# A graph network and a mixture of experts: expert tiles of two 128-row slots in place of one 256-row slot

## The chip, the cores and the metric

The kernel runs on one core of a Trainium2 chip. The metric is the device time of one execution in microseconds. It was 646.38 us, the median of 3 runs (644.43 to 646.75). A change of about 0.5% is what a measurement of this kernel can tell.

## The reference

Input `x` has 16 batches of 512 nodes with 128 features, so 8192 tokens. Two stages run one after the other:

```python
def gnn(x, adj, alpha, w, d, fc_w, fc_b):          # x is layer-normed
    h = x @ fc_w.T + fc_b
    w_eff = w * clip(d, 0, 1) @ w.T
    for _ in range(8):
        h = h + (sigmoid(alpha) * 0.5 * (adj @ h - h) + h @ w_eff - h + x) / 8
    return h

def ffn(x, router_w, w1, w2, w3):                  # 8 experts, hidden size 341
    probs = softmax(x @ router_w.T)
    gates = the two largest of probs, divided by their sum
    return sum over the two experts e of gates[e] * ((silu(x @ w1[e].T) * (x @ w3[e].T)) @ w2[e].T)

x = x + gnn(layernorm(x), ...)
x = x + ffn(layernorm(x), ...)
```

## The kernel before

**Graph stage.** The 8 steps are written as powers of the adjacency matrix, prepared once. The batches go in 8 groups of 2 (`NG`, `GB`); `body(g)` on each engine does the matmuls of group g and, between them, the router work of groups g-1 and g-2. The order of each engine's instructions is written by hand, and engines meet only at semaphores. In the bodies 0 to 2, `weights(k)` splits the expert weights W1, W3 and W2 into a high and a low f16 half: ScalarE writes the high half, VectorE the low half in one instruction (three for W2).

**Routing.** For each group VectorE picks the two experts of each token (`first_choice`, `second_choice`), computes gates (`gates`) and the row of each of the two copies in a buffer in device memory (`place`). GpSimd scatters the rows there (`group_moves`, L507). The buffer `slots` has one region per expert, cut into slots of `SLOT` = 256 rows. A slot belongs to one expert; the last slot of an expert may be filled with padding rows.

**Tables.** The expert tiles are run from a table with two numbers per tile: the first row and the expert. It is made in three parts, since slots fill up while the graph stage still runs: part 0 (tiles 0 to 39) from the first six groups, part 1 (40 to 47) from the first seven, part 2 (48 to 70) at the end. Each part is a chain of small dependent VectorE operations (`table_counts`, `table_places`, for part 2 `table_last_counts`, `table_last_places`), a transpose on TensorE (`table(part)`, L1554) and a copy (`table_copy`, L1275). Part 0 is made in the last `body`, before the last chunks of `z_lo`.

**Expert tiles.** There are `NTILES` = 71 tiles of 256 rows. For each, SP reads the row number from the table and issues one DMA transpose (L421), which brings 256 rows as a high and a low f16 half with features on partitions, and one plain DMA (L424) with gates and the output row. Loads run up to 8 tiles ahead. TensorE then does

- `early`: reads the tile's expert number from the table into a register (L1603);
- `front` (L1640 to L1642): for 3 chunks of the hidden size and for W1 and W3, three matmuls (high x high, high x low, low x high); the weights are the loaded operand, addressed with the register, and 256 rows stream;
- `back` (L1390 to L1392): for the two halves of 128 rows, 3 chunks x 3 matmuls with W2 streaming.

ScalarE computes silu and the high half of the hidden values and, after `back`, the gated output (`y_out`, L782), VectorE the product with the second matrix and the low half (`hidden`). GpSimd scatters the output rows (`put_tile`, L563). The loop is in software pipeline order (`tiles_loop`): tiles 0 to 15 are narrow, they use three PSUM banks in turn, wait chunk by chunk (`h_whole{c}`), and between them (`between(t)`) runs what is left of the last groups: second part of the graph matmuls, layer norm, routing, tables. From tile 16 two sets of banks alternate, and `front` of tile t+2 is issued ahead of `back` of tile t:

```python
def step(t, u):
    front(t + 2, (u + 2) % UNROLL)
    back(t, u)
    late(t + 2, (u + 2) % UNROLL)
    early(t + 3, (u + 3) % UNROLL)
```

Tiles 16 to 55 are a hardware loop of 8 tiles, the rest is unrolled. **Tail.** Output rows are read back (`load_y`), the two copies are summed and added to x (`sums`, then `pair` and `combine`) and stored. Three of twelve `sums` lie in the last three tiles (`FIRST_SUM`).

## Time and profile before

| | |
|---|---|
| median of 3 runs | 646.38 us |
| the profiled execution, its own time | 646.1 us |
| its span | 644.3 us |
| granted TensorE clock, mean | 0.95 |
| stages: until the first front / narrow tiles / wide tiles / tail | 341.4 / 82.8 / 185.3 / 34.8 us |

The span goes from the first to the last instruction. Times in the rows are microseconds from its start, durations of single register operations are nanoseconds. PE is TensorE's array, PEld its weight loads, DVE VectorE, ACT ScalarE, POOL GpSimd, SP the sync engine; a q behind the name (PEldq, SPq) is that engine's sequencer or queue. A granted clock of 1.00 is 2.4 GHz, 0.50 is 1.2 GHz. The duration of a matmul contains its way through the array, so the distance between two starts tells what one costs. `[a <-b]` behind a row is the idle time before it and what ended it; "issue" means that the engine waited for nothing that the profile shows.

### The profile page before, as it was taken

Reading aid. Unit: us, or ns where it says so; the run is one execution under the profiler, and the core shown is the slowest. Engines: PE = TensorE matmul, PEld = TensorE weight load, DVE = VectorE, ACT = ScalarE, POOL = GpSimd, SP = SyncE. Lnnn points to the kernel's source line nnn. Section 1 sums busy time; section 2 is a strip of 40 time slices with the busy share of each in tenths; the row PEclk is TensorE's granted clock in tenths of the full one; section 3 lists DMA queues with packets and bytes.
Section 4 is the critical chain, followed back from the end, with each engine's and each line's share of the span. In section 5 each row is a group of like instructions: output and inputs, shape, how many; then the busy total and the mean of one; then the engine's idle time right before and its main releaser. Section 6 shows DMA issues by size and latency. Waiting matters only on the chain.

```text
span 644.3 us, 15714 instructions
## 1 busy us (share of the span) xinstructions
PE 556.6 (86%) x5061; PEld 411.9 (64%) x5062; DVE 424.3 (66%) x1390; ACT 353.0 (55%) x762; POOL 321.8 (50%) x360
## 2 busy tenths in 40 slices
PE   3989998997999999999979897789998799999700
PEld 1545574664767576666647786678887688888600
DVE  3976366676868677777648568846666366666664
ACT  2434247565463746465335687657676376777620
POOL 2100013273574757474742877647777466666600
PEclk9999999998999999999979989989999799999855
DMA  6452000310010111011114333423435443435688
GB/s 202 132 185 88 2 1 14 148 33 27 28 36 27 36 36 32 28 36 32 36 44 64 83 79 78 91 52 92 94 85 136 91 94 85 88 83 156 236 257 260
DMA packets 88117, 54.85 MB, mean 85 GB/s; under 512 B 63925, under 2 KB 80821, under 8 KB 86634
## 3 DMA queue, kind: packets, MB, share of 16 engines
q1 hardware_dynamic: 79418, 35.79, 22.4%
q0 software_dynamic: 8640, 18.30, 8.8%
q8 instruction: 34, 0.56, 0.4%
q14 instruction: 25, 0.20, 0.1%
HBM read 22.27 MB, written 24.58 MB: 73 GB/s over the span
## 4 chain that ended last, share of the span: by engine, by line
PE 59%; DVE 16%; POOL 8%; ACT 6%; issue 5%; DMA 3%; SPq 2%; DVEq 0%; ACTq 0%; POOLq 0%
PE ps L1390 13%; PE ps L1391 13%; PE ps L1392 13%; PE ps L1640 7%; PE ps L1642 6%; PE ps L1641 6%; POOL slots L507 4%; POOL rstd L528 2%; DVE stage L1327 1%; DMA B<-ybuf 1%; ACT xn L645 1%; DVE B L1332 1%; DVE gb L906 1%; DMA stage<-in_adj_t 1%; POOL rstd L496 1%
## 5 line engine op out<-in xcount | busy, mean ns | idle before, releaser
L563 POOL DMA_INDIRECT ybuf<-xu,B x142 | 141.7, 998 | 76.8 <-ACT xu L782 47.3
L507 POOL DMA_INDIRECT slots<-pay,idx x128 | 130.2, 1017 | 94.0 <-DVE idx L1088 59.9
L1640 PE MATMUL ps<-B,W 128*128 128x256 f16 x426 | 118.2, 278 | 22.4 <-DVE stage L1327 10.2
L1642 PE MATMUL ps<-B,W 128*128 128x256 f16 x426 | 118.0, 277 | 0.0
L1641 PE MATMUL ps<-B,W 128*128 128x256 f16 x426 | 117.8, 277 | 0.0
L1346 DVE TENSOR_TENSOR B<-stage,B 128x256 f16<-128x256 f32 x165 | 60.5, 422 | 51.4 <-ACT B L586 49.6
L1390 PE MATMUL ps<-W,B 128*128 x426 | 79.0, 224 | 2.0 <-ACT xu L782 2.0
L1391 PE MATMUL ps<-W,B 128*128 x426 | 78.7, 224 | 0.0
L1392 PE MATMUL ps<-W,B 128*128 x426 | 78.6, 223 | 0.0
L586 ACT ACTIVATE B<-stage 128x768 f16<-128x768 f32 (+2 forms) x104 | 65.4, 656 | 15.7 <-DVE stage L1327 10.7
L496 POOL TENSOR_TENSOR rstd<-var,mhalf 128x4 f32<-128x4 f32 x16 | 20.0, 1253 | 102.2 <-DVE var L821 102.0
L1342 DVE SCALAR_TENSOR_TENSOR stage<-ps,stage 128x768 f32<-128x768 f32 x55 | 52.7, 958 | 25.3 <-ACT stage L768 24.1
L768 ACT ACTIVATE stage<-ps 128x768 f32<-128x768 f32 x55 | 44.6, 811 | 40.7 <-PE ps L1642 39.6
L1640 PEld LDWEIGHTS ps<-B,W 128*128 x426 | 42.1, 99 | 37.0 <-issue 30.0
L586 ACT ACTIVATE zb<-ps 128x128 f16<-128x128 f32 (+1 forms) x128 | 28.3, 274 | 51.9 <-PE ps L1392 51.3
L782 ACT ACTIVATE xu<-ps,B 128x128 f32<-128x128 f32 x142 | 44.4, 363 | 21.5 <-PE ps L1392 20.5
L1390 PE MATMUL ps<-B,Xh 128*128 128x512 f16 x128 | 48.5, 379 | 2.9 <-DVE B L891 2.9
L971 DVE SCALAR_TENSOR_TENSOR X<-ps,X 128x128 f32<-128x128 f32 x64 | 18.5, 289 | 47.3 <-ACT zb L586 47.3
L1391 PE MATMUL ps<-B,Xh 128*128 128x512 f16 x128 | 48.5, 379 | 0.0
L1392 PE MATMUL ps<-B,Xh 128*128 128x512 f16 x128 | 48.5, 379 | 0.0
L1642 PEld LDWEIGHTS ps<-B,W 128*128 x426 | 42.2, 99 | 5.6
L1641 PEld LDWEIGHTS ps<-B,W 128*128 x426 | 42.3, 99 | 4.5
(245 smaller groups left out, 1403.7 us busy)
## 6 DMA issues: line engine op xcount, KB each, us to landing
X<-in_x SPq DMA_DIRECT2D x8, 512.0 KB, 4.1
out_rows<-X SPq DMA_DIRECT2D x8, 512.0 KB, 4.9
stage<-in_w_t SPq DMA_DIRECT2D x2, 1364.0 KB
ybuf<-xu,B POOLq DMA_INDIRECT x142
slots<-pay,idx POOLq DMA_INDIRECT x128, 2.4
gb<-ybuf SPq DMA_DIRECT2D x2, 1024.0 KB, 5.0
ub<-ybuf SPq DMA_DIRECT2D x2, 1024.0 KB, 7.5
zb<-ybuf SPq DMA_DIRECT2D x2, 1024.0 KB, 9.0
```

The lines of the kernel that those rows point to most:

```text
L507: nc.gpsimd.indirect_dma_start(out=slots, out_offset=bass.IndirectOffsetOnAxis(ap=places[:, k, tt:tt + 1], axis=0), in_=rows[:, tt, :], in ...
L563: nc.gpsimd.indirect_dma_start(out=ybuf, out_offset=bass.IndirectOffsetOnAxis(ap=XS[:, u, a, 0:1], axis=0), in_=Y[:, u % NY, a, :], in_off ...
L586: copy = lambda o, i, sc=1.0: nc.scalar.activation(o, i, ACT.Copy, scale=sc)
L768: nc.scalar.activation(sil[:, q], banks(u)[:, :, 0:SLOT], ACT.Silu, scale=p2(-SW)).then_inc(s("sil"), 1)
L1342: v.scalar_tensor_tensor(hf[:, q], banks(u)[:, :, SLOT:2 * SLOT], p2(-SW), sil[:, q], ALU.mult, ALU.mult).then_inc(s("h_whole"), 1)
L1346: ins = v.tensor_tensor(Hh[:, q, 1, c], hf[:, q, c], Hh[:, q, 0, c], ALU.subtract)
L1390: mm(out_ap, lhs(0), rhs(0), start=first, stop=False)
L1391: mm(out_ap, lhs(0), rhs(1), start=False, stop=False)
L1392: return mm(out_ap, lhs(1), rhs(0), start=False, stop=last)
L1640: mm(o, hi, XTf[:, u, 0], start=True, stop=False)
L1641: mm(o, hi, XTf[:, u, 1], start=False, stop=False)
L1642: ins = mm(o, lo, XTf[:, u, 0], start=False, stop=True)
```

## The change

- A slot has 128 rows, and a tile is a pair of consecutive slots, each with its own expert. `NTILES` is 68 (the rows of 136 slots). The table has two entries per tile.
- SP reads two rows and issues two transposes and two plain DMAs per tile. TensorE and ScalarE load two expert numbers. `front` does its three matmuls for each slot (128 rows stream), `back` takes the expert of each half.
- The table's parts are tiles 0 to 43, 44 to 51, 52 to 67. Part 0 is made in pieces through the last body, parts 1 and 2 in pieces from tile 14 to tile 33 (before: tiles 11 to 15). Parts 1 and 2 use another PSUM bank. `front` of tile 17 waits for the last `place` rather than for the last table.
- The low halves of W3 and W2 are made in quarters of two experts, between the chunks of `z_lo`; W1's, in the first body, stays whole.
- The narrow tiles' extra work is one tile later in places; `second_choice` and `place` are cut in two; the last group's moves begin at tile 14 and come every second tile (before: 11, every third). At the join, `hidden(0, 0)` comes ahead of `place_rows`, and TensorE does half of the graph matmuls ahead of `prefix`.
- Tiles 16 to 39 are unrolled too; the loop runs over 40 to 55.

```diff
-SLOT = 256
+SLOT = 128
+TILE = 2 * SLOT
 CAP = TOKENS + SLOT
-NTILES = (2 * TOKENS + E * (SLOT - 1)) // SLOT
-SPARES = NTILES - 2 * TOKENS // SLOT
+NTILES = -(-((2 * TOKENS + E * (SLOT - 1)) // SLOT) // 2)
+SPARES = 2 * NTILES - 2 * TOKENS // SLOT
...
-FIRST_SUM = 68
+LOOP = 5 * UNROLL
+FIRST_SUM = 65
...
-    return (groups * 2 * TOKENS // NG - E * (SLOT - 1)) // SLOT // UNROLL * UNROLL
+    return (groups * 2 * TOKENS // NG - E * (SLOT - 1)) // TILE
...
+        def slot_expert(t, a):
+
+            pair = tabi[0:1, 1, 2 * t:2 * t + 2] if isinstance(t, int) else \
+                tabi[0:1, 1].rearrange("p (t a) -> p t a", a=2)[:, bass.ds(t, 1)].rearrange("p t a -> p (t a)")
+            return pair[:, a:a + 1]
 
...
 
             end = OLD // UNROLL * UNROLL
-            with eng.Fori(WIDE, end, UNROLL) as t0:
+            for t in range(WIDE, LOOP):
+                between(t)
+                step(t, t % UNROLL)
+            with eng.Fori(LOOP, end, UNROLL) as t0:
...
                     u = t % UNROLL
-                    r = sp.value_load(tabi[0:1, 0, t:t + 1], min_val=0, max_val=ROWS - SLOT)
+                    row = [sp.value_load(tabi[0:1, 0, n:n + 1], min_val=0, max_val=ROWS - SLOT) for n in (2 * t, 2 * t + 1)]
                     if t >= UNROLL:
                         sp.wait_ge(s("h_done2"), t - UNROLL + 1)
-                    sp.dma_start_transpose(XTf[:, u], slots.bitcast(F16)[bass.ds(r, SLOT), 0:2 * D]).then_inc(s(f"xt{u}"), 16)
+                    for a in range(2):
+                        sp.dma_start_transpose(XTf[:, u, :, a * SLOT:(a + 1) * SLOT],
+                                               slots.bitcast(F16)[bass.ds(row[a], SLOT), 0:2 * D]).then_inc(s(f"xt{u}"), 16)
                     if t >= UNROLL:
                         sp.wait_ge(s(f"put{u % NY}"), 32 * ((t - UNROLL) // NY + 1))
-                    sp.dma_start(XS[:, u], slots[bass.ds(r, SLOT), D:].rearrange("(a p) w -> p a w", a=2)).then_inc(s(f"xs{u}"), 16)
+                    for a in range(2):
+                        sp.dma_start(XS[:, u, a], slots[bass.ds(row[a], SLOT), D:]).then_inc(s(f"xs{u}"), 16)
 
             sp.wait_ge(s("table"), 1)
...
 
-            first_move = 11
+            first_move = 14
             for t in range(NTILES):
+                if t == 2:
+                    ln2_rstd(NG - 1, 1)
                 if t == 0:
                     group_moves(NG - 2, 0, 2)
                 elif t < 7:
                     group_moves(NG - 2, t + 1, t + 2)
-                if 1 <= t <= NP:
-                    ln2_rstd(NG - 1, t - 1)
+                if t == 1:
+                    ln2_rstd(NG - 1, 0)
                 if t == first_move:
                     route(NG - 1)
-                if t >= first_move and (t - first_move) % 3 == 0:
-                    n = (t - first_move) // 3
+                if t >= first_move and (t - first_move) % 2 == 0:
+                    n = (t - first_move) // 2
                     group_moves(NG - 1, n, n + 1)
                 put_tile(t)
...
-            expert = [act.alloc_register(f"act_expert{u}") for u in range(UNROLL)]
+            expert = [[act.alloc_register(f"act_expert{u}_{a}") for a in range(2)] for u in range(UNROLL)]
 
             def expert_of(t, u):
-                act.reg_load(expert[u], tabi[0:1, 1, t:t + 1] if isinstance(t, int) else tabi[0:1, 1, bass.ds(t, 1)])
+                for a in range(2):
+                    act.reg_load(expert[u][a], slot_expert(t, a))
...
                     ins = nc.scalar.activation(Y[:, u % NY, a], ps[:, 4, a * D:(a + 1) * D], ACT.Identity,
-                                               scale=XSf[:, u, a, bass.ds(e + 1, 1)])
+                                               scale=XSf[:, u, a, bass.ds(e[a] + 1, 1)])
...
-            def weights(k):
+            def weights(k, part, parts):
 
                 dve.wait_ge(s("f_hi"), k + 1)
+                n = E // parts
+                mine = slice(part * n, (part + 1) * n)
                 if k < 2:
                     src = stage[:, 0:E * HID].rearrange("p (e h) -> p e h", e=E)
                     t = (W1, W3)[k]
-                    ins = v.scalar_tensor_tensor(t[:, 1, :, 0:HID], src, p2(SW), t[:, 0, :, 0:HID], ALU.mult, ALU.subtract)
+                    ins = v.scalar_tensor_tensor(t[:, 1, mine, 0:HID], src[:, mine], p2(SW), t[:, 0, mine, 0:HID],
+                                                 ALU.mult, ALU.subtract)
                 else:
                     dve.wait_ge(s("zero_w"), 1)
                     for c in range(HC):
                         n = min(P, HID - c * P)
                         src = stage[0:n, c * E * D:(c + 1) * E * D].rearrange("p (e d) -> p e d", e=E)
-                        ins = v.scalar_tensor_tensor(W2[0:n, 1, :, c, :], src, p2(SW), W2[0:n, 0, :, c, :],
+                        ins = v.scalar_tensor_tensor(W2[0:n, 1, mine, c, :], src[:, mine], p2(SW), W2[0:n, 0, mine, c, :],
                                                      ALU.mult, ALU.subtract)
-                ins.then_inc(s("f_split"), 1)
+                if part == parts - 1:
+                    ins.then_inc(s("f_split"), 1)
 
             def next_stats(b):
                 if b < NB:
...
                 x2_chunk(h, 0)
                 x2_chunk(h, 1)
                 bias_add(b0)
+                if g == NG - 1:
+                    table_first()
                 v_lo(b1, 1, 0)
+                if g == NG - 1:
+                    table_shares(0)
                 next_lo(b1 + 1)
                 ln2_lo(h, 0)
                 v_lo(b1, 1, 1)
                 z_lo(b0, 0, (0, 1))
                 ln2_lo(h, 1)
-                z_lo(b0, 0, (2, 3))
+                z_lo(b0, 0, (2,))
+                if g == NG - 1:
+                    table_places(0)
+                z_lo(b0, 0, (3,))
                 bias_add(b1)
                 next_stats(b1 + 2)
+                if g == NG - 1:
+                    table_copy(0)
+                for c in range(NC - 1):
+                    z_lo(b1, 1, (c,))
+                    if g < 3:
+                        weights(g, c, NC)
+                first_choice(h)
+                z_lo(b1, 1, (NC - 1,))
                 if g < 3:
-                    weights(g)
-                if g == NG - 1:
-                    table_first()
-                z_lo(b1, 1, (0, 1, 2))
-                first_choice(h)
-                z_lo(b1, 1, (3,))
+                    weights(g, NC - 1, NC)
 
             tile_no = k32[:, C_TILE:C_TILE + 1]
             first_row = k32[:, C_EB:C_EB + E]
...
                 saved.wait()
                 table_counts(0, run3[:])
-                table_places(0)
-                table_copy(0)
 
             body0()
             for g in range(1, NG):
                 body(g)
-            second_choice(NG - 2)
+            second_mask(NG - 2, second_choice(NG - 2))
 
             def between(t):
 
                 if 1 <= t <= NP:
                     x2_chunk(NG - 1, t - 1)
-                if 3 <= t < 3 + NP:
-                    ln2_lo(NG - 1, t - 3)
-                if t == 7:
+                if 4 <= t < 4 + NP:
+                    ln2_lo(NG - 1, t - 4)
+                if t == 8:
                     first_choice(NG - 1)
-                if t == 8:
-                    second_choice(NG - 1)
                 if t == 9:
+                    steps_of["second"] = second_choice(NG - 1)
+                if t == 10:
+                    second_mask(NG - 1, steps_of["second"])
+                if t == 11:
                     gates(NG - 1)
-                if t == 10:
+                if t == 12:
                     v.tensor_copy(prev[:], run[:]).then_inc(s("counted"), 1)
                     dve.wait_ge(s("counted"), 1)
-                    place(NG - 1)
-                if t == 11:
+                    steps_of["place"] = place(NG - 1)
+                if t == 13:
+                    place_rows(NG - 1, steps_of["place"])
+                if t == 14:
                     table_counts(1, prev[:])
-                if t == 12:
+                if t == 16:
+                    table_shares(1)
+                if t == 18:
                     table_places(1)
-                if t == 13:
+                if t == 20:
                     table_copy(1)
+                    v.tensor_copy(padrow[:], run[:]).then_inc(s("regions"), 1)
+                if t == 22:
                     dve.wait_ge(s("tab_rows"), 2)
                     table_last_counts()
-                if t == 14:
+                if t == 24:
+                    table_last_old()
+                if t == 26:
+                    table_last_new()
+                if t == 28:
                     table_last_places()
-                if t == 15:
+                if t == 30:
+                    table_last_rows()
+                if t == 33:
                     table_copy(2)
 
+            steps_of = {}
 
             def hidden(t, u):
 
...
-                    pe.wait_ge(s("route"), NG + 1)
                 for c in range(COLS):
-                    ins = mm(psR[0:1, 3 * P + c * n:3 * P + (c + 1) * n], rows_t[0:n, c:c + 1], ident32[0:n, 0:n], start=True, stop=True)
...
                 body(g)
 
-            expert = [pe.alloc_register(f"expert{u}") for u in range(UNROLL)]
+            expert = [[pe.alloc_register(f"expert{u}_{a}") for a in range(2)] for u in range(UNROLL)]
 
             def early(t, u):
 
-                pe.reg_load(expert[u], tabi[0:1, 1, t:t + 1] if isinstance(t, int) else tabi[0:1, 1, bass.ds(t, 1)])
+                for a in range(2):
+                    pe.reg_load(expert[u][a], slot_expert(t, a))
...
                 if 1 <= t <= NP:
                     s2(NG - 1, True, (t - 1,))
-                if t == 5:
+                if t == 6:
                     rt(NG - 1, 0)
                     rt(NG - 1, 1)
-                if t == 6:
+                if t == 7:
                     logits(NG - 1)
-                if t == 9:
+                if t == 11:
                     prefix(NG - 1)
-                if t == 13:
+                if t == 19:
                     table(1)
-                if t == 15:
+                if t == 32:
                     table(2)
 
 
...
 
-                e = pe.snap(expert[u], min_val=0, max_val=E - 1)
+                e = [pe.snap(expert[u][a], min_val=0, max_val=E - 1) for a in range(2)]
                 pe.wait_ge(s(f"xt{u}"), landed(t, u))
                 if not narrow(t):
                     if isinstance(t, int) and t == WIDE + 1:
-                        pe.wait_ge(s("table"), 3)
+                        pe.wait_ge(s("route"), NG + 1)
                     elif not (isinstance(t, int) and t < WIDE + 2):
                         pe.wait_ge(s("h_whole"), wide_count(t - 2))
                 for c in range(HC):
                     if isinstance(t, int) and 0 < t <= WIDE:
                         pe.wait_ge(s(f"h_whole{c}"), t)
                     for n, W in enumerate((W1, W3)):
-                        wp = lambda h: W[:, h, bass.ds(e, 1), c * P:(c + 1) * P].rearrange("p a h -> p (a h)")
-                        o = (ps[:, c] if narrow(t) else banks(u)[:, c])[:, n * SLOT:(n + 1) * SLOT]
-                        hi, lo = wp(0), wp(1)
-                        mm(o, hi, XTf[:, u, 0], start=True, stop=False)
-                        mm(o, hi, XTf[:, u, 1], start=False, stop=False)
-                        ins = mm(o, lo, XTf[:, u, 0], start=False, stop=True)
+                        for a in range(2):
+                            wp = lambda h: W[:, h, bass.ds(e[a], 1), c * P:(c + 1) * P].rearrange("p a h -> p (a h)")
+                            o = (ps[:, c] if narrow(t) else banks(u)[:, c])[:, n * TILE + a * SLOT:n * TILE + (a + 1) * SLOT]
+                            rows = lambda h: XTf[:, u, h, a * SLOT:(a + 1) * SLOT]
+                            hi, lo = wp(0), wp(1)
+                            mm(o, hi, rows(0), start=True, stop=False)
+                            mm(o, hi, rows(1), start=False, stop=False)
+                            ins = mm(o, lo, rows(0), start=False, stop=True)
                     ins.then_inc(s(f"h_done{c}"), 1)
 
             def back(t, u):
 
                 q = u % 2
-                e = pe.snap(expert[u], min_val=0, max_val=E - 1)
+                e = [pe.snap(expert[u][a], min_val=0, max_val=E - 1) for a in range(2)]
                 pe.wait_ge(s("h_parts"), t + 1)
                 if not (isinstance(t, int) and t < 1):
                     pe.wait_ge(s("y_ready"), t)
                 for a in range(2):
                     o = ps[:, 4, a * D:(a + 1) * D]
                     for c in range(HC):
-                        wp = lambda h: W2[:, h, bass.ds(e, 1), c, :].rearrange("p a d -> p (a d)")
+                        wp = lambda h: W2[:, h, bass.ds(e[a], 1), c, :].rearrange("p a d -> p (a d)")
                         ins = passes(o, lambda h: Hh[:, q, h, c, a * P:(a + 1) * P], wp, c == 0, c == HC - 1)
                 ins.then_inc(s("y_done"), 1)
 
...
             front(0, 0)
+            s2(NG - 1, False, (0,))
             prefix(NG - 2)
-            s2(NG - 1, False)
+            s2(NG - 1, False, (1,))
             tiles_loop(pe, early, front, back, between)
```

## Rows read from the trace of the kernel before

**Rows 1.** The page: busy us of each engine (its share of the span) x instructions.

```profile
PE 556.6 (86%) x5061; PEld 411.9 (64%) x5062; DVE 424.3 (66%) x1390; ACT 353.0 (55%) x762; POOL 321.8 (50%) x360
```

**Rows 2.** Busy time by stretch: stretch, length, each engine (x instructions), granted clock, DMA.

```profile
341.40:424.20 82.80, 68.19 (x745) 59.37 (x743) 60.89 (x235) 53.91 (x148) 53.00 (x56) 0.97 0.39 78
424.20:609.50 185.30, 174.19 (x1963) 153.35 (x1961) 113.25 (x220) 124.17 (x220) 122.50 (x124) 0.97 0.44 109
609.50:644.30 34.80, 0.00 (x0) 0.00 (x0) 19.48 (x29) 6.64 (x12) 2.02 (x3) 0.50 0.80 247
455.15:458.27 3.12, 3.12 (x36) 2.77 (x37) 1.86 (x5) 2.20 (x4) 2.22 (x3) 1.00 0.48 105
608.00:610.00 2.00, 1.39 (x14) 1.12 (x11) 1.32 (x2) 1.08 (x3) 1.29 (x2) 0.50 0.10 33
```

**Rows 3.** TensorE in order of time, one wide tile: start, us, engine, line, operation.

```profile
455.15 0.28 PE L1640 MATMUL ps<-B,W 128*128 128x256 f16 x1 [0.16 <-issue]
...
457.02 0.27 PE L1642 MATMUL ps<-B,W 128*128 128x256 f16 x1
...
458.08 0.22 PE L1392 MATMUL ps<-W,B 128*128 x1
458.27 0.28 PE L1640 MATMUL ps<-B,W 128*128 128x256 f16 x1
```

**Rows 4.** Who waited for whom: us in total, times, longest.

```profile
PEld ps L1640 <- issue: 30.0, 46, 6.3
...
PE ps L1640 <- DVE stage L1327: 10.2, 7, 3.3
...
PEld ps L1554 <- DVE rows_t L1227: 4.5, 1, 4.5
```

**Rows 5.** The waits of TensorE in 110 to 160 us.

```profile
PE ps L1390 <- DVE zb L972: 6.5, 3, 3.5
```

**Rows 6.** Register operations of lines L1640 and L1390: count, ns min/median/max, first and last.

```profile
L1640 PEldq FUSED_REGOPS  x213: 46/46/46, 340.9 to 601.6; - x107
L1640 PEldq ALU_OP  x213: 32/32/42, 341.1 to 601.8; - x107
...
L1390 PEldq FUSED_REGOPS  x213: 46/46/46, 350.0 to 607.7; - x107
```

**Rows 7.** TensorE's weight loads at the start of the back of tile 69.

```profile
604.82 0.10 PEld L1390 LDWEIGHTS ps<-W,B 128*128 128x128 f16 x1 [1.18 <-issue]
...
605.07 0.10 PEld L1390 LDWEIGHTS ps<-W,B 128*128 128x128 f16 x1
...
605.35 0.10 PEld L1390 LDWEIGHTS ps<-W,B 128*128 128x128 f16 x1
605.47 0.10 PEld L1391 LDWEIGHTS ps<-W,B 128*128 128x128 f16 x1
```

**Rows 8.** TensorE's matmuls in the back of tile 70.

```profile
607.27 0.29 PE L1390 MATMUL ps<-W,B 128*128 x1 [1.01 <-ACT xu L782]
...
609.08 0.31 PE L1392 MATMUL ps<-W,B 128*128 x1
```

**Rows 9.** Line L1603 on TensorE, 339 to 341.3 us: ns min/median/max, first and last start.

```profile
L1603 PEldq TENSOR_LOAD <-stage x2: 323/406/490, 339.9 to 340.4; - x2
```

**Rows 10.** SP's queue in order of time: the first tile's load and some later ones.

```profile
335.79 1.32 SPq L421 DMA_TRANSPOSE B<-slots  x1
...
499.00 1.25 SPq L421 DMA_TRANSPOSE B<-slots  x1
...
506.69 1.21 SPq L421 DMA_TRANSPOSE B<-slots  x1
508.10 0.42 SPq L424 DMA_DIRECT2D B<-slots  x1
509.26 1.22 SPq L421 DMA_TRANSPOSE B<-slots  x1
```

**Rows 11.** TensorE's first matmul of tile 40.

```profile
502.55 0.39 PE L1640 MATMUL ps<-B,W 128*128 128x256 f16 x1 [6.12 <-DMA B<-slots]
```

71 lines of the change are left out of this document (44 added, 27 removed).

## Prediction

> **What bounds the kernel now.** I read the page first. TensorE is busy for 86% of the span, VectorE for 66%, the others for less [rows 1]. That is an average, so I cut the span into stages [rows 2]: 341.4 us until the first expert tile starts (graph stage), 82.8 us for the 16 narrow tiles, which share the cores with the rest of the last group, 185.3 us for the 55 wide tiles, and 34.8 us in which TensorE does nothing (last sums and stores). The tiles are 268.1 us, so the question is what one tile costs.
>
> One wide tile lasts 3.12 us, from the first matmul of a front at 455.15 to the next front's at 458.27 [rows 3]. Its 18 matmuls of 256 columns start 0.11 us apart (455.15 to 457.02 is 17 steps), and 457.02 to 458.08 is one more such step and 17 of 0.056 us between its 18 matmuls of 128 columns. That is 1.98 + 1.00 = 2.98 us of array. The rest is at the seam, and the row of 455.15 says "issue" there: nothing was waited for but the sequencer. The waits say it for the whole run: 30.0 us in 46 pieces, "issue", ahead of the front's first weight load [rows 4]. So TensorE's sequencer is about as slow as its array here. It has work of its own, because the weights are addressed with the expert number in a register: the front computes 3 + 3 addresses per tile at each of L1640 and L1642 (213 + 213 each over 71 tiles), the back 3 at L1390 [rows 6] and 3 at L1391. That is 12 and 6, and the code has exactly 12 and 6 distinct weight blocks per tile (3 chunks x 2 matrices x high/low; 3 chunks x high/low, the second half of rows using them again): one address operation per distinct block, none shared.
>
> What does one cost? A back that starts with an empty queue shows it [rows 7]. In its first half a group of three weight loads (L1390, L1391, L1392) has two address operations ahead of it, at L1390 and L1391; the groups start at 604.82, 605.07 and 605.35, and the load behind the sixth operation at 605.47: five steps in 0.65 us, 0.25 for the first two, 0.28 for the next two, 0.12 for the last. I take 0.125 us per address operation: 0.25 us per group of three, where the array needs 0.168. With 256 columns a group takes 0.33 us in the array, and the sequencer gets ahead.
>
> **The change, part by part.**
>
> *Two slots per tile: fewer tiles.* NTILES falls from 71 to 68 (135.9 slots of 128, in pairs). At 3.12 us that is 9.4 us less, if a tile cost the same.
>
> *Array.* The front's 18 matmuls of 256 columns become 36 of 128. 36 x 0.056 = 2.0 us against 1.98: nothing. Even at half clock the back's 18 matmuls start 0.106 us apart (607.27 to 609.08, clock 0.50) [rows 8, 2], so all 54 would need 5.8 us.
>
> *TensorE's sequencer.* Each half tile has its own expert, so the front has 24 distinct blocks and the back 12: 36 address operations, 18 more, at 0.125 us: 2.25 us per tile. There is a second table load in `early`: two in a row took 0.49 and 0.32 us, the second with 0.06 around it [rows 9]: 0.38. Two more register moves at `snap`, which I put at 0.09 each, an estimate between an address operation's own 0.046 [rows 6] and its step of 0.125: 0.18. In sum 3.12 + 2.25 + 0.38 + 0.18 = 5.93 us per tile. What hides it? Nothing: the sequencer is in order, a tile's array work is 3.0 us, and no other engine is needed meanwhile. Bounds: if the second load and the moves fit into what the seam has already and an operation costs 0.12, it is 3.12 + 2.16 = 5.3; the slowest group of three took 0.28 (605.07 to 605.35) instead of 0.25, so one of its steps took about 0.15: if every step did, 36 x 0.025 = 0.9 more than 5.93, 6.8. (The 0.046 by itself would give 4.5, but no stretch with an empty queue runs at it.) I take 5.93, since three steps of five stand at 0.12 to 0.13 and the dear one has no cause that would repeat in each.
>
> *SP's queue.* A tile is now two transposes, two row loads, two table loads. Undisturbed, a tile before took (506.69 to 509.26, 2.57): transpose 1.21, row load 0.42, the rest register work, 0.94 [rows 10]. What a transpose of half the rows costs is not shown. Bounds: it is constant like the plain load (1.21), or proportional (0.61); between them, a fixed 0.42 as the plain load and the rest halved, 0.82, which I take because both kinds share the issue path. Register work doubles at most, 1.8. So 1.64 + 0.84 + 1.8 = 4.3 us, bounds 3.9 and 5.1. All are above 3.12 and all below 5.93: SP would bind only if TensorE did not. The Trainium skill ("DMA: Bandwidth & Descriptors", the table of sequencer times) gives 631 cycles of issue for a transpose of small tiles; by it, as an estimate at the 1.2 GHz that "Advanced Engine Details and Errata", Clock Domains, states for SP's sequencer, a transpose would take 0.53 and SP about 3.7 us. No row here has that size; it is the price at which rival 3 gets cheaper.
>
> *ScalarE, VectorE, GpSimd* do the same work per tile: 2.2, 1.9 and 2.2 us of 3.12 [rows 2]. ScalarE gets a second table load of about 0.3 us. None comes near 5.93.
>
> *First table in the last body.* Before, TensorE stood 4.5 us for it, behind a chain of dependent VectorE steps [rows 4]. Split and moved ahead it costs TensorE nothing. But the first front then waits for its input: the first transpose was issued at 335.79 [rows 10], and later in the run a front that waited for its own started 3.55 us after the issue (499.00, 502.55) [rows 10, 11]; with a second, half transpose behind the first that is 339.8 to 340.6, against 341.4. I credit 0.5 us.
>
> *Weights split in four.* A split is one VectorE instruction (three for W2) ahead of work that TensorE waits for; TensorE waited 6.5 us in 3 pieces in 110 to 160 us, up to 3.5 us each [rows 5]. Quarters between the chunks mostly fit. I credit 6.5 us, bounds 3 and 9.
>
> *Table pieces over tiles 14 to 33, other order at the join, moves every second tile.* The narrow tiles lost 10.2 us to VectorE in 7 waits, and the last group's rows came 6.1 us late [rows 4, 11]. With a sequencer that needs 5.93 us per tile all these waits lie under it: VectorE and POOL have twice the time. The new pieces stand ahead of `hidden` on VectorE's queue, some 1 to 3 us each in every second tile by their 5 to 15 small steps; VectorE's slack of 4 us per tile covers them.
>
> **Sum.** Front 0 starts at 341.4 - 6.5 - 0.5 = 334.4. 68 x 5.93 = 403.2. The graph work among the narrow tiles (96 matmuls of 256 columns, 10.5 us, and small ones, 12 in all) hides only in part, as the queue runs full: 8. Two last waits of 1.0, as now (the second stands in [rows 8]): 2. The tail keeps its 34.8: its nine remaining sums are the same in number. 334.4 + 403.2 + 8 + 2 + 34.8 = 782.4 us of span, and 1.8 around it (646.1 - 644.3): 784 us. The profiled execution, 646.1, is the median of the runs (646.4) within 0.1%, so nothing is corrected.
>
> **Rivals.**
> 1. *SP's queue binds* (chance 0.06). The compiler would keep TensorE at 18 address operations, and TensorE at about 3.7 us per tile. For it: nothing in the trace, only that the matmuls of one block share an address. Against: distinct blocks never do. Then tiles come at SP's 4.3 to 5.1 us: first load at 335.8 - 6.5 = 329.3, 68 x 4.3 = 292, about 8 us from the last load to the last back, 34.8: 664 + 2 = 666 us, up to 720 at 5.1.
> 2. *The array becomes the bound.* Rows 7 can be read as a property of pairs of load and matmul, not of addresses: 604.82 to 605.47 is seven pairs, 0.093 us each. 54 x 0.093 + 0.14 = 5.2 us per tile, 334.4 + 353 + 10 + 34.8 + 2 = 734 us, chance 0.03, and inside the range. The backs in a full queue, at 0.056 [rows 3], speak against it. The Trainium skill ("TensorE: Matmul & The Clock Gate", Back-to-back issue gap) states about 81 ns per matmul for N = 128 in a stream of load and matmul; the row of 0.056 disagrees; by the page, as an estimate, the array would need 54 x 0.081 = 4.4 us per tile, still under 5.93.
> 3. *Faster* (0.03): addresses are not doubled, a half transpose costs half, and SP lets TensorE run at 3.9 us: 329.3 + 265 + 8 + 34.8 + 2 = 639 us. It decides at the point where a tile costs (644.3 - 34.8 - 10 - 334.4) / 68 = 3.9 us; below it the three saved tiles and the removed waits win. TensorE alone, with 3.12 + 0.38 + 0.18 = 3.7, would be there.
> 4. *No change* (0.01) is that point met by accident.
> 5. *Slower still* (0.06): every step at 0.15 us, and the code of 24 more unrolled tiles fetched late, over 6.8 us per tile: 850 us and more.
>
> **Numbers.** The forecast has 0.81. Its own range is 5.3 to 6.8 us per tile, 741 to 843 us. The range for 8 in 10 leaves out rivals 1, 3, 4 and half of 5, and adds to the forecast's own the bounds of the weights and of the graph work: 730 to 850. Slower by over 0.5% (what this kernel's measurement can tell) 0.96, same 0.01, faster 0.03.
>
> **What would show it.** Register operations at the front's lines 24 per tile and at the back's 12; a tile period of 5.3 to 6.8 us in the wide stage; "issue" as the largest idle of TensorE and its weight loads, near 190 us; three matmuls per 0.25 us in a front; VectorE's, ScalarE's and POOL's busy share in the wide stage about halved; no wait of TensorE on the tables; SP's issues 4 to 5 us per tile where nothing holds them; the clock lower in places, at no cost. Wrong would be: 18 address operations, or a period near SP's. Then rival 1 or 3 holds.

## The result: 777 us, slower by a fifth

The changed kernel takes 777.03 us (median of 4 runs, 776.21 to 777.55); the kernel before took 646.03 us (median of 4 runs beside them). The ratio is 1.203, with a 95% interval of 1.201 to 1.205. The forecast was 784 us, range 730 to 850.

The page of the changed kernel, its line of busy times (us, share of the span, instructions), and the chain that ended last:

```profile
PE 652.9 (84%) x6177; PEld 468.4 (60%) x6178; DVE 420.0 (54%) x1390; ACT 342.7 (44%) x750; POOL 317.9 (41%) x354
...
PE 58%; DVE 13%; issue 10%; ACT 7%; POOL 7%; DMA 3%; SPq 1%; DVEq 0%; ACTq 0%; POOLq 0%
```

VectorE, ScalarE and GpSimd have done the same work (424.3, 353.0 and 321.8 us in [rows 1]) in a longer span. TensorE's busy time has grown by 96 us; its share is 84% as against 86%, so the share by itself tells nothing. The same stages as in [rows 2]: narrow tiles, wide tiles, the end, and one wide tile (stretch, length, PE, PEld, DVE, ACT, POOL with their instructions, granted clock, DMA share, GB/s):

```profile
337.10:432.60 95.50, 84.03 (x969) 68.96 (x970) 50.76 (x170) 51.43 (x140) 47.37 (x51) 0.97 0.30 60
432.60:740.60 308.00, 255.89 (x2852) 200.34 (x2852) 115.92 (x255) 115.02 (x214) 126.18 (x123) 0.98 0.27 66
740.60:775.20 34.60, 0.14 (x2) 0.00 (x0) 19.15 (x29) 6.52 (x12) 2.12 (x3) 0.50 0.81 248
472.58:478.34 5.76, 4.88 (x54) 3.74 (x55) 2.06 (x4) 2.17 (x5) 2.11 (x2) 1.00 0.38 61
```

The first tile starts 4.3 us earlier (337.1 for 341.4), the end is unchanged, and all that is lost lies in the tiles: 403.5 us for 268.1. A wide tile lasts 5.76 us here, for 3.12 in [rows 3]; the median over the wide tiles, from back to back, is 5.82. In it VectorE, ScalarE and GpSimd are busy for little over 2 us each, so none of them holds it. TensorE's matmuls in that tile (start, duration, engine, line):

```profile
472.58 0.23 PE L1716 MATMUL ps<-B,W 128*128 128x128 f16 x1 [0.77 <-issue]
472.65 0.22 PE L1717 MATMUL ps<-B,W 128*128 128x128 f16 x1
472.71 0.23 PE L1718 MATMUL ps<-B,W 128*128 128x128 f16 x1
472.89 0.23 PE L1716 MATMUL ps<-B,W 128*128 128x128 f16 x1
...
473.13 0.22 PE L1716 MATMUL ps<-B,W 128*128 128x128 f16 x1
...
473.36 0.22 PE L1716 MATMUL ps<-B,W 128*128 128x128 f16 x1
...
475.51 0.22 PE L1718 MATMUL ps<-B,W 128*128 128x128 f16 x1
475.84 0.23 PE L1464 MATMUL ps<-W,B 128*128 x1
...
477.35 0.22 PE L1466 MATMUL ps<-W,B 128*128 x1
478.34 0.23 PE L1716 MATMUL ps<-B,W 128*128 128x128 f16 x1 [0.77 <-DVE stage L1416]
```

This is the picture that was predicted. Three matmuls of a group start 0.06 to 0.07 us apart, about as fast as the array takes them; then nothing starts until the next group, 0.22 to 0.34 us after the first. The front lasts 2.93 us for its 12 groups, the back 1.51 for its 6, the seam from the back's last matmul to the next front 0.99 (0.19 in [rows 3]). The reader should see that a duration of 0.22 us bridges the hole between two groups: the profile books the inside of a front as busy. Only the seams show as idle time, in the waits (us in total, times, longest):

```profile
PEld ps L1716 <- issue: 68.5, 71, 5.2
...
PE ps L1716 <- DVE stage L1416: 31.0, 36, 1.0
...
PEld ps L1464 <- issue: 21.6, 75, 1.2
PE ps L1716 <- issue: 20.5, 25, 1.5
```

The 31.0 us put down to VectorE are no wait for VectorE. The gap at 478.34 is as long as the one at 472.58 that is called "issue"; the semaphore was set when L1416 ended, at 477.57 (476.61 and 0.96), and TensorE's sequencer came to read it later. What it did until then is in the register operations (count, ns min/median/max, first and last start):

```profile
L1716 PEldq FUSED_REGOPS  x408: 46/46/46, 337.0 to 732.0; - x136
L1716 PEldq ALU_OP  x408: 32/32/42, 337.5 to 732.5; - x136
...
L1464 PEldq FUSED_REGOPS  x408: 46/46/46, 348.9 to 739.8; - x136
```

The table loads and the `snap` in the seam ahead of 478.34, from the same view over 477 to 479 us:

```profile
L1677 PEldq TENSOR_LOAD <-stage x2: 297/306/315, 477.3 to 477.7; - x2
...
L1700 PEldq FUSED_REGOPS  x1: 38/38/38, 478.0 to 478.0; - x1
```

408 operations over 68 tiles are 6 per tile, for each of six kinds (both kinds at L1716 and L1718, one at L1464 and at L1465): 36 per tile, for 18 in [rows 6]. Two table loads lie in each seam. The two `snap`s of a front are one operation of 38 ns (L1700), and the two of a back another (L1724).

The trace keeps the start of each of these operations to the nanosecond, and the views round it to 0.1 us. From 472.278 to 478.038, the 5.76 us of this tile, they follow each other closely: 36 address operations, two loads, two `snap`s, two semaphore waits. From one start to the next an address takes 0.124 us (`FUSED_REGOPS`) or 0.113 (`ALU_OP`, half of a front's), five of the 36 in this tile 0.16 to 0.22; a load 0.36 and 0.37; a `snap` 0.10; a wait 0.11. The addresses are 4.63 us of the 5.76, the loads 0.73. Why some addresses take longer isn't shown.

The kernel before has the same account, 12 x 0.124 + 6 x 0.113 + 0.37 and five other operations of about 0.1 each: 3.0 of the 3.16 us of its wide tile. Its sequencer was already as long as its array work (2.98 in the prediction), so whatever was added to it had to show.

SP's queue, an early tile (start, duration of the stretch):

```profile
364.87 2.53 SPq L440 DMA_TRANSPOSE B<-slots  x2
367.60 1.42 SPq L445 DMA_DIRECT2D B<-slots  x2
370.29 1.19 SPq L440 DMA_TRANSPOSE B<-slots  x1
```

Over the run (ns min/median/max):

```profile
L440 SPq DMA_TRANSPOSE B<-slots x136: 1167/1192/2092, 333.2 to 703.8; - x136
```

A transpose of 128 rows takes the queue 1.19 us, one of 256 rows took 1.21 to 1.22 in [rows 10]. The quickest tiles take SP 4.93 us, from first transpose to first transpose; the mean over the run is 5.5, since single transposes take up to 2.09 and the eight pad writes stand in one block of 9.93. SP has no pause of more than 0.5 us from the first load to 660 us: it is nearly as late as TensorE, which the chain doesn't tell.

### The profile page after: what moved, and what is told of

Its sections match the earlier page's. It is cut to its first block, busy times and chain, and to the rows that moved or that the text cites. A ratio compares the mean times of both kernels' runs of the same rounds, so it can differ in the third digit from the quotient of the medians.

```text
span 775.2 us, 19625 instructions
## 1 busy us (share of the span) xinstructions
PE 652.9 (84%) x6177; PEld 468.4 (60%) x6178; DVE 420.0 (54%) x1390; ACT 342.7 (44%) x750; POOL 317.9 (41%) x354
## 4 chain that ended last, share of the span: by engine, by line
PE 58%; DVE 13%; issue 10%; ACT 7%; POOL 7%; DMA 3%; SPq 1%; DVEq 0%; ACTq 0%; POOLq 0%
PE ps L1716 13%; PE ps L1465 10%; PE ps L1464 10%; PE ps L1466 8%; PE ps L1718 7%; PE ps L1717 6%; POOL slots L528 4%; DVE stage L1416 4%; ACT stage L792 3%; POOL rstd L549 2%; DMA B<-ybuf 1%; DVE gb L930 1%; DMA stage<-in_adj_t 1%; ACT xn L668 1%; DMA slots<-pay,idx 1%
## 5 line engine op out<-in xcount | busy, mean ns | idle before, releaser
L1716 PE MATMUL ps<-B,W 128*128 128x128 f16 x816 | 182.1, 225 | 56.9 <-DVE stage L1416 31.0
L1718 PE MATMUL ps<-B,W 128*128 128x128 f16 x816 | 181.8, 225 | 0.0
L1717 PE MATMUL ps<-B,W 128*128 128x128 f16 x816 | 179.4, 222 | 0.0
L1716 PEld LDWEIGHTS ps<-B,W 128*128 x816 | 79.5, 97 | 87.7 <-issue 68.5
L1416 DVE SCALAR_TENSOR_TENSOR stage<-ps,stage 128x768 f32<-128x768 f32 x52 | 49.8, 958 | 110.8 <-ACT stage L792 110.8
L1464 PE MATMUL ps<-W,B 128*128 x408 | 93.2, 229 | 10.0 <-ACT xu L806 2.1
L1420 DVE TENSOR_TENSOR B<-stage,B 128x256 f16<-128x256 f32 x156 | 57.0, 421 | 79.7 <-ACT B L609 78.2
L792 ACT ACTIVATE stage<-ps 128x768 f32<-128x768 f32 x52 | 42.1, 810 | 131.2 <-PE ps L1718 128.6
L1465 PE MATMUL ps<-W,B 128*128 x408 | 93.3, 229 | 0.3
L1466 PE MATMUL ps<-W,B 128*128 x408 | 90.1, 222 | 0.0
L1718 PEld LDWEIGHTS ps<-B,W 128*128 x816 | 79.6, 98 | 8.8 <-issue 0.7
L1717 PEld LDWEIGHTS ps<-B,W 128*128 x816 | 80.8, 99 | 0.0
L806 ACT ACTIVATE xu<-ps,B 128x128 f32<-128x128 f32 x136 | 42.7, 363 | 69.7 <-PE ps L1466 69.5
L609 ACT ACTIVATE B<-stage 128x768 f16<-128x768 f32 (+2 forms) x101 | 62.2, 646 | 1.3 <-DVE stage L1401 0.6
L517 POOL TENSOR_TENSOR rstd<-var,mhalf 128x4 f32<-128x4 f32 x16 | 17.5, 1092 | 105.4 <-DVE var L845 105.2
L1464 PEld LDWEIGHTS ps<-W,B 128*128 128x128 f16 x408 | 39.5, 97 | 25.5 <-issue 20.3
L1464 PE MATMUL ps<-B,Xh 128*128 128x512 f16 x128 | 48.6, 380 | 0.7 <-DVE B L915 0.7
L1465 PE MATMUL ps<-B,Xh 128*128 128x512 f16 x128 | 48.6, 379 | 0.0
L1465 PEld LDWEIGHTS ps<-W,B 128*128 128x128 f16 x408 | 39.5, 97 | 14.4 <-issue 1.1
```

The costliest lines, as they stand in the source:

```text
L609: copy = lambda o, i, sc=1.0: nc.scalar.activation(o, i, ACT.Copy, scale=sc)
L792: nc.scalar.activation(sil[:, q], banks(u)[:, :, 0:TILE], ACT.Silu, scale=p2(-SW)).then_inc(s("sil"), 1)
L1416: v.scalar_tensor_tensor(hf[:, q], banks(u)[:, :, TILE:2 * TILE], p2(-SW), sil[:, q], ALU.mult, ALU.mult).then_inc(s("h_whole"), 1)
L1420: ins = v.tensor_tensor(Hh[:, q, 1, c], hf[:, q, c], Hh[:, q, 0, c], ALU.subtract)
L1464: mm(out_ap, lhs(0), rhs(0), start=first, stop=False)
L1465: mm(out_ap, lhs(0), rhs(1), start=False, stop=False)
```

## Experiments

My theory was: 18 more address operations at about 0.12 us and one more table load make the tile, on an engine whose array has slack. The rivals were the shorter matmuls themselves (0.093 us per pair of load and matmul), SP's queue, and, once the result was there, that the order of the work was to blame. All times are medians of device time, with the ratio to the kernel before on the same chip and its 95% interval. The wide tile is the median from back to back, without the short last steps. The last column counts what TensorE does.

| kernel | us | ratio [95%] | wide tile | addresses, loads per tile |
|---|---|---|---|---|
| before | 646.2 | 1 | 3.16 | 18, 1 |
| e1 before, matmuls cut | 647.72 | 1.002 [1.001, 1.004] | 3.18 | 18, 1 |
| e9 meant as e1 + a load | 647.59 | 1.003 [1.001, 1.005] | 3.22 | 18, 1 |
| e10 + back's addresses doubled | 701.45 | 1.085 [1.082, 1.089] | 4.30 | 24, 2 |
| e2 + all addresses doubled | 797.21 | 1.234 [1.231, 1.237] | 5.72 | 36, 2 |
| after | 777.03 | 1.203 [1.201, 1.205] | 5.82 | 36, 2 |
| e5 after, one transpose | 774.9 | 1.198 [1.195, 1.201] | 5.81 | 36, 2 |
| e4 after, address shared | 747.07 | 1.158 [1.155, 1.161] | 4.91 | 18, 1 |
| e6 both | 655.8 | 1.014 [1.009, 1.020] | 3.77 | 18, 1 |
| e3 order alone | 633.57 | 0.981 [0.979, 0.984] | 3.16 | 18, 1 |
| e7 e3 without quarters | 637.78 | 0.987 [0.984, 0.989] | 3.18 | 18, 1 |
| e8 e3, pad writes spread | 625.01 | 0.966 [0.964, 0.969] | 3.18 | 18, 1 |

**The cut alone (e1)**, the kernel before with the front's 18 matmuls of 256 columns as 36 of 128, in the same weights:

```diff
-                        mm(o, hi, XTf[:, u, 0], start=True, stop=False)
...
+                        for a in range(2):
+                            o = (...)[:, n * SLOT + a * P:n * SLOT + (a + 1) * P]
+                            rows = lambda h: XTf[:, u, h, a * P:(a + 1) * P]
+                            mm(o, hi, rows(0), start=True, stop=False)
...
```

> The kernel before, with each 256-row matmul of the front cut into two of 128 rows that use the same weight address: 36 matmuls instead of 18, still 12 address operations. Address theory: two small matmuls cost the array 2 x 0.056 us against 0.109, the sequencer gets no new address: a wide tile stays at 3.1 to 3.2 us and the time at 646 to 652 us. Rival (pairs of load and small matmul cost 0.09 us each): a tile of about 4.9 us and 740 us or more.

It costs 1.6 us in 647. Its matmuls in a front, where the sequencer keeps up:

```profile
457.98 0.22 PE L1644 MATMUL ps<-B,W 128*128 128x128 f16 x1
458.03 0.22 PE L1642 MATMUL ps<-B,W 128*128 128x128 f16 x1
458.09 0.22 PE L1643 MATMUL ps<-B,W 128*128 128x128 f16 x1
458.14 0.22 PE L1644 MATMUL ps<-B,W 128*128 128x128 f16 x1
```

Each pair of load and matmul takes 0.056 us, all 54 of a tile about 3.0. Rival 2 falls. The Trainium skill ("TensorE: Matmul & The Clock Gate", Back-to-back issue gap) gives 81 ns for such a stream at N = 128; this trace disagrees, with 56, which is what the same section's formula for a single matmul gives.

**Two registers (e2)**: as e1, but each half takes its own register, which holds the same number. This brings the second table load with it. Nothing else differs from e1: same tiles, same data, one transpose.

```diff
-            expert = [pe.alloc_register(f"expert{u}") for u in range(UNROLL)]
+            expert = [[pe.alloc_register(f"expert{u}_{a}") for a in range(2)] for u in range(UNROLL)]
...
-                e = pe.snap(expert[u], min_val=0, max_val=E - 1)
+                e = [pe.snap(expert[u][a], min_val=0, max_val=E - 1) for a in range(2)]
...
+                            wp = lambda h: W[:, h, bass.ds(e[a], 1), c * P:(c + 1) * P].rearrange("p a h -> p (a h)")
+                            hi, lo = wp(0), wp(1)
```

> The kernel before with the same cut, but each 128-row half has a register of its own for the expert number (loaded twice, same number), so that TensorE computes 24 + 12 addresses per tile as in the changed kernel; everything else, 71 tiles and SP's one transpose included, is as before. Address theory: the tile goes from 3.12 to 5.8 us as after, the waits of the narrow tiles vanish under it: 785 to 805 us. If SP's doubled queue or the tables made the loss, it stays near the cut kernel's time, under 665 us.

This one edit takes 149.5 us (797.21 for 647.72) and makes the tile 2.54 us longer. Its waits are those of the changed kernel, though its slots and its SP queue are those of before:

```profile
PEld ps L1643 <- issue: 71.3, 72, 2.9
PE ps L1643 <- DVE stage L1342: 36.9, 43, 1.0
PE ps L1643 <- issue: 19.4, 23, 1.3
```

**How much is the address, how much the load (e9, e10).** e9 was to add the second table load alone, e10 to double the back's six addresses on top of it. e9 against e1:

```diff
+                for a in range(2):
+                    pe.reg_load(expert[u][a], ...)
...
+                e = [pe.snap(expert[u][a], min_val=0, max_val=E - 1) for a in range(2)]
```

e10 against e2 (the front takes each block once, by the first register):

```diff
-                            wp = lambda h: W[:, h, bass.ds(e[a], 1), ...
+                        wp = lambda h: W[:, h, bass.ds(e[0], 1), ...
```

> The kernel before, cut as in the first experiment, with the expert number loaded into two registers per tile but only the first used: 12 + 6 addresses, one table load and one or two register moves more on TensorE's sequencer. Theory: 0.38 us for the load and 0 to 0.18 for the moves, so a wide tile of 3.5 to 3.7 us and 0.45 x 55 = 25 us and little in the narrow tiles, which wait anyway: 664 to 680 us. If loads run beside the address operations, 648 us.

> As the last, but the second half of the back uses the second register: 12 + 12 addresses. Theory: 6 more at 0.125 us, 0.75 us: a wide tile of 4.3 to 4.4 us, and with 0.2 to 0.5 us more in the narrow tiles 55 x 0.75 + 5 = 46 us more than the last: 705 to 728 us. If the cost of an address shows only in a front, the last one's time.

e9 tells nothing of a second load: its program doesn't have one on TensorE, since nothing used the second register. So its 647.59 us, near the 648 that I had given loads that run beside the address operations, speaks for nothing of the kind. Line L1604 of e9, and then of e10 (with the `snap`):

```profile
L1604 PEldq TENSOR_LOAD <-stage x71: 296/302/490, 341.5 to 604.0; - x71
```

```profile
L1604 PEldq TENSOR_LOAD <-stage x142: 294/303/493, 339.8 to 654.3; - x142
...
L1651 PEldq FUSED_REGOPS  x71: 37/43/58, 350.8 to 660.9; - x71
```

So e9 is e1's kernel with some register moves more (45 instructions over the run), and repeats it (1.003 and 1.002). The two steps that remain fix the prices: from e10 to e2 twelve addresses make the tile 1.42 us longer, 0.118 each, which is six at 0.124 and six at 0.113. From e1 to e10 six addresses of the back and one load make it 1.12 longer; six at 0.124 are 0.74, and 0.38 is left for the load. No run has the load alone, but from the start of a table load to the next operation e10's trace has 0.36 us. e10 stays 3.5 us below the range that I had given it (705 to 728): that sum stood on an e9 with a second load and up to 0.18 us of moves, and the narrow tiles took only 3 us more than e1's.

**The changed kernel with one address for both slots (e4)**, which computes the second slot with the first slot's expert on TensorE. As in e9 the unused register takes its table load with it (68 loads on TensorE, not 136), so addresses and load go together here, other than the expectation says:

```diff
-                            wp = lambda h: W[:, h, bass.ds(e[a], 1), ...
+                        wp = lambda h: W[:, h, bass.ds(e[0], 1), ...
...
-                        wp = lambda h: W2[:, h, bass.ds(e[a], 1), c, :]...
+                        wp = lambda h: W2[:, h, bass.ds(e[0], 1), c, :]...
```

> The changed kernel, in which TensorE takes the first slot's expert for the weights of both slots (so the second slots are computed with the wrong weights): 12 + 6 addresses per tile, all DMAs and both table loads kept. Theory: TensorE needs about 3.7 us per tile, and then SP's queue binds, whose first eight loads, which wait for nothing, came 4.9 to 5.5 us apart in the changed kernel: 715 to 745 us. If SP had room, it would be 640 us; if the addresses were not the cause, 770 us or more.

It gains 30 us and stays 2 us above the range that I had given it, up to 745. What is late next is SP: the waits name the tile's input 45 times (once, 4.8 us, in the changed kernel).

```profile
PEld ps L1716 <- issue: 111.5, 54, 10.9
PE ps L1716 <- DMA B<-slots: 98.8, 45, 10.7
```

The mean wide tile is 5.44 us (the median 4.91), and SP needs 5.45 in the mean for the same tiles (4.93 at the least) without a pause of 0.5 us until 698 us. So SP sets the time here. The longest wait, 10.7 us at 577.26, comes behind the block of pad writes (562.30, 9.72 us). And the changed kernel has two bounds close to each other: SP's 5.45 lies hidden only 0.4 us under TensorE's mean of 5.84 (median 5.82), and e4's profiled execution, the quickest of five with 741.79, gains its 35 us by that 0.4 in each wide tile (20) and in the narrow ones (13).

**One transpose per tile (e5)**, with the addresses left doubled; TensorE reads the first slot's rows for both. **Both (e6).**

```diff
-                    for a in range(2):
-                        sp.dma_start_transpose(XTf[:, u, :, a * SLOT:(a + 1) * SLOT],
-                                               slots.bitcast(F16)[bass.ds(row[a], SLOT), 0:2 * D]).then_inc(s(f"xt{u}"), 16)
+                    sp.dma_start_transpose(XTf[:, u, :, 0:SLOT],
+                                           slots.bitcast(F16)[bass.ds(row[0], SLOT), 0:2 * D]).then_inc(s(f"xt{u}"), 16)
```

> The changed kernel without the second transpose of each tile: TensorE takes the first slot's rows for both halves (the second half is computed from the wrong rows), with all 24 + 12 addresses. SP's queue needs 1.2 us less per tile. Theory: SP was hidden under TensorE's sequencer, so nothing changes: 773 to 778 us, a tile of 5.8 us. If SP had been the bound, 700 us or less.

> Both taken out of the changed kernel: one transpose per tile and the first slot's expert for the weights of both halves (12 + 6 addresses). Theory: TensorE's sequencer at about 3.7 us per tile and SP at 3.7 to 4.1: 335 + 68 x 3.9 + 12 + 35 + 2 = 649 us, range 635 to 665, which is about the time before although three tiles are saved. If it stays over 700 us, a third cost of the two-slot tiles is missing.

By itself the transpose is worth 2 us (774.9 for 777.0, about what separates runs of one kernel); with the address shared as well it is worth 91 (655.8 for 747.07). That is the sign of a bound under another. e6 isn't free of SP either; its queue in the wide stage:

```profile
443.32 1.19 SPq L443 DMA_TRANSPOSE B<-slots  x1
444.71 0.95 SPq L448 DMA_DIRECT2D B<-slots  x2
446.94 1.20 SPq L443 DMA_TRANSPOSE B<-slots  x1
```

3.62 us in the quickest tiles for one transpose, two loads and two register loads, 4.1 in the mean, which is also the mean tile of TensorE (median 3.77). So SP binds again. Even with both costs taken away, slots of 128 rows don't beat the kernel before (1.009 to 1.020 of its time).

**The rest of the change without the slots (e3)**: slots of 256 rows as before, with everything else: quarters of the weights, first table in the last body, the order at the join, table pieces over tiles 14 to 33, moves from tile 14 every second. Only the bounds of the table's parts go back with the slots.

```diff
-SLOT = 128
-TILE = 2 * SLOT
+SLOT = 256
+TILE = SLOT
...
-                    row = [sp.value_load(...) for n in (2 * t, 2 * t + 1)]
+                    r = sp.value_load(tabi[0:1, 0, t:t + 1], min_val=0, max_val=ROWS - SLOT)
```

> Everything of the change but the two-slot tiles: slots of 256 rows, 71 tiles, one expert per tile; table pieces, weights in four, the order at the join, the moves, the unrolled tiles as changed. Theory: this part is a gain by itself that the two-slot tiles hide: TensorE's waits on the splits, the first table, VectorE in the narrow tiles and the last group's rows go: 620 to 635 us. Rival: the pieces only move the waits: 640 to 650 us.

633.57 us, 1.9% faster than before. So the change was two: the order gives 12.6 us, the slots take 143.5. In the profiled executions the first front is at 335.8 (5.6 us earlier), the 16 steps from the narrow tiles' first back on take 63.7 us for 76.3, and the wide tiles give 5.5 back. Where, the waits and SP's queue show:

```profile
PE ps L1706 <- DMA B<-slots: 12.8, 3, 8.5
```

```profile
475.39 0.42 SPq L439 DMA_DIRECT2D B<-slots  x1
476.67 9.65 SPq L452 DMA_DIRECT2D slots<-in_pad  x8
487.09 1.25 SPq L436 DMA_TRANSPOSE B<-slots  x1
```

Eight pad writes stand in a block ahead of the load of tile 40, whose front waits 8.53 us for it at 490.32.

**Without the quarters (e7)**: e3 with each weight split whole.

```diff
-                for c in range(NC - 1):
-                    z_lo(b1, 1, (c,))
-                    if g < 3:
-                        weights(g, c, NC)
+                if g < 3:
+                    weights(g, 0, 1)
+                z_lo(b1, 1, range(NC - 1))
```

> The kernel of 256-row slots with the rest of the change, but W3 and W2 split whole again, ahead of the last chunks. Theory: of the 12.6 us that the rest of the change gained, the quarters made 3 to 7: 636 to 641 us. If the quarters do nothing, 633 to 634.

637.78 us: the quarters are worth 4.2 us in the median, and 3.4 at the first front (335.8 for 339.2, one execution each).

**Pads spread (e8)**: e3 with one pad write ahead of the loads of tiles 30, 32, to 44; the block is gone.

```diff
+FIRST_PAD = 30
...
+                    if FIRST_PAD <= t < FIRST_PAD + 2 * E and (t - FIRST_PAD) % 2 == 0:
+                        put_pad((t - FIRST_PAD) // 2)
```

> The kernel of 256-row slots with the rest of the change, and SP's eight writes of padding rows, until now one block of 9.65 us between the loads of tiles 39 and 40, are issued one at a time ahead of the loads of tiles 30, 32, ... 44. Theory: tile 40's 8.5 us wait for its input and the clock loss behind it go, SP has 0.5 us to spare per tile and takes 1.2 us per two tiles: 622 to 628 us. Rival: SP or GpSimd, which are late there anyway, carry the lateness on: 630 to 634 us.

625.01 us (624.08 to 626.29), 3.4% faster than before and the fastest of all. Its waits, and its queue:

```profile
PEld ps L1711 <- issue: 22.7, 41, 3.8
...
PE ps L1711 <- DMA B<-slots: 8.7, 6, 3.4
```

```profile
447.46 0.44 SPq L449 DMA_DIRECT2D B<-slots  x1
448.69 0.61 SPq L433 DMA_DIRECT2D slots<-in_pad  x1
450.03 1.25 SPq L446 DMA_TRANSPOSE B<-slots  x1
```

The longest wait for a load is 3.4 us instead of 8.5, and the wide tiles take 7.4 us less than in e3.

## Why the prediction was right, by its steps

The mechanism was right, and the sum was 7 us too long: the first front came 2.7 us later than forecast, and the tiles took 9.7 less.

| term | predicted | measured |
|---|---|---|
| first front | 334.4 | 337.1 |
| 68 tiles | 68 x 5.93 = 403.2 | 68 x 5.82 = 395.8 |
| graph work and last waits | 10 | 403.5 - 395.8 = 7.7 |
| end | 34.8 | 34.6 |
| span | 782.4 | 775.2 |

*Address operations.* 24 and 12 per tile, as counted from the distinct blocks. At 0.125 each the 18 new ones were to be 2.25 us; at 0.124 and 0.113 they are 2.17. Reading one step from a back with an empty queue [rows 7] was sound; the back just doesn't have the cheaper kind.

*Second load and the moves.* 0.38 predicted for the load, 0.36 measured. The mis-sized term is "two more register moves", 0.18: there are none more. The kernel before has one operation for its `snap` in the front and one in the back already, and the changed kernel has one each for two. The rows (before, then after) show one kind of operation at each line; 5 more at L1626 and 36 more at L1648 are of the other kind:

```profile
L1626 PEldq MOVE  x61: 29/29/37, 340.8 to 600.3; - x61
...
L1648 PEldq FUSED_REGOPS  x35: 41/41/41, 426.1 to 557.4; - x35
```

```profile
L1724 PEldq FUSED_REGOPS  x68: 37/38/58, 348.8 to 737.3; - x68
```

On e1's median of 3.18 the sum is 3.18 + 2.17 + 0.36 = 5.71, and e2 has 5.72. From the 3.16 of the kernel before it is 5.69, and the changed kernel has 5.82. That 0.1 lies in the addresses that take longer than 0.125: their excess is 0.25 us per wide tile in the changed kernel and 0.13 in the kernel before. The 3.12 of the prediction was one quick tile, 0.04 below the median. So a term too many (0.18) and addresses put a little too dear stood against slower steps that had been left out: part of the closeness is luck.

*Array.* Nothing, as said; e1 shows it, and with it that rival 2 was none.

*SP's queue.* Mis-sized: 4.3 us per tile forecast, 4.93 measured in the quickest tiles and 5.5 in the mean, above the upper bound of 5.1. The half transpose is constant, 1.19, not 0.82, and the spread and the pad writes had no term. It made no difference only because TensorE was slower still, by 0.4 us: that margin was luck. Rival 1 had the mechanism right for a kernel whose addresses are shared, and there (e4) SP rules, at 747 us rather than the 666 to 720 of rival 1. Rival 3 needed a half transpose at half the price. e6, with one transpose per tile at 1.19, is that case with the addresses shared, and takes 656 us: rival 3 was out even so. The estimate from the 631 cycles of the Trainium skill ("DMA: Bandwidth & Descriptors", the table of sequencer times) was 0.53 us; the trace disagrees, with 1.19.

*Start of the tiles.* 7.0 us credited, 4.3 measured. One execution says little here: with the same graph stage the first front is at 341.4 to 343.2 in the five traces of the old order (mean 342.4) and at 335.4 to 337.3 in the six of the new (mean 336.3), so the gain is rather 6 us. The weights are the larger term: 6.5 credited, 3.4 at the first front by e7 and 4.2 in the median time, at the low end of the bounds of 3 and 9. The first transpose was issued at 333.19, 2.6 us before that of [rows 10], and the front followed 3.89 us later, where 4.0 to 4.8 was taken.

*Narrow tiles.* The waits for VectorE and for the tables [rows 4] are gone, as forecast; of TensorE's waits for the tile's input one of 4.8 us is left. But "all these waits lie under it" hid that the edits do pay: e3 shows 12.6 us in those 16 steps once TensorE is quick.

*What would show it.* Three matmuls per 0.25 us, 36 operations, the period, the other engines' shares (VectorE's 61 to 38% of the wide stage, ScalarE's 67 to 37, GpSimd's 66 to 41) and the clock (0.98) came as said. "Issue near 190 us" did not: the largest idle of the weight loads is indeed "issue", but 68.5 and 21.6 us, with 31.0 and 20.5 before the matmuls. The reason is in the tile above: the holes between groups are bridged by the 0.22 us of a matmul.

One place looks like a stall and is none: 9.72 us lie between the backs of tiles 13 and 14, because the fronts go from one tile ahead to two there, and the fronts of tiles 15 and 16 both lie between. At the end the backs follow each other at 2.72 and 2.89 us, which gives it back.

## What to carry to other kernels

When a tile is cut into parts with a register-held index each, count the distinct blocks that the index selects: each cost TensorE's sequencer 0.12 us here, and a part also brings its own table load (0.36) and its own issues on the DMA queue, which did not get cheaper with size. Compare a queue by its mean, not by its quickest tile: SP's 5.5 was far closer to the bound than its 4.93. Saving 3 tiles of 71 can't pay for that; it would at under 3.9 us per tile. And a change of several parts is worth splitting: the part that reorders the work, with the pad writes spread, runs in 625 us.

## What the hardware showed that I had not expected

- Fronts 1 to 3 of the changed kernel take 1.95 to 2.02 us where nearly all later ones take 2.8 to 3.0. Graph matmuls stood ahead of them in the array, and the sequencer had begun on the addresses meanwhile (at 345.79 for a front that starts at 346.78). The same 24 operations add nothing to a front while the array has a backlog.
- A DMA transpose holds SP's queue for 1.19 us with 128 rows and 1.22 with 256.
- A pad write takes SP 0.61 us to issue and, with the register load ahead of it, 1.2 (9.65 / 8 in e3's block). With half the bytes, in the changed kernel, the block took no less (9.93).
- A second register that holds the same number as the first costs as much as one with another number (e2 has 36 operations and 5.72 us per tile): the addresses go by the register, not by its value.
- A table load whose register TensorE doesn't use isn't in the program at all (e4, e6, e9).
